# Expert work of an attention and mixture kernel cut into one-slot pieces, with copies and biases moved into the attention loop

## What was changed

- An expert use of `bank_f` takes one slot (two products of 128 x 128 for each half of the hidden width) where it took two; the steps between uses go from 2.1 to 1.12. VectorE reads half as much each time, twice as often. The last "down" goes from step 189 to 217, the second gather from 192 to 220, the second SiLU from 215 to 248.
- TensorE multiplies the identity 9 and then 8 times at the start of the prologue. The input comes in chunks of 4, 4, 8, 8 and 8 tiles, and is normalised in groups of 4, 4, 8 and 16.
- The 16 products that fold the first layer's bias move from the prologue to steps 4 to 7 of the loop; so do the filling of the scatter buffers with zeros and the copies of the second weights.
- `p_dram` holds the stabiliser's rows too and, copied inside DRAM at step 2, the high part three times, so that a unit from the third on is loaded in 8 transfers where it took 20.
- Routing of the first half: count at step 3 (was 7), assignment at 3 to 6 (was 8 to 12), scatter at 6 (was 13). A scatter waits for its own quarter of the scaled rows. Stores of the experts' output go to SP's queue.

```diff
-ROUTE_AT = (0, 16)
-COUNT_AT = (7, 23)
-SCATTER_AT = (13, 30)
-MOE_STEP = 2.1
+RANK_AT = ((0, 0, 1, 1, 2, 2), (13, 14, 15, 16, 18, 19))
+COUNT_AT = (3, 20)
+ASSIGN_AT = ((3, 4, 4, 5, 6), (21, 22, 23, 24, 26))
+BIAS_AT = 4
+SCATTER_AT = (6, 22)
+MOE_STEP = 1.12
+WARM = (9, 8)
+X_CHUNKS = ((0, 4), (4, 4), (8, 8), (16, 8), (24, 8))
+NORMS = ((0, 4), (4, 4), (8, 8), (16, 16))
...
 # SP
-            for c in range(FC):
-                sp.dma_start(w2_dram[:, :, c * D:(c + 1) * D], W2[:, c * P:(c + 1) * P, :]).then_inc(w2_kept, 16)
...
-                if g == 4:
-                    zero_z(0)
...
+                    sp.dma_start(k_ring[32 * j:32 * j + PROWS, n % 2, :].bitcast(F32), p_dram[head, 0:PROWS, tokens]
+                                 ).then_inc(kq_in[n % 2], 16)
+                    sp.dma_start(q_ring[32 * j:32 * j + KROWS, n % 2, :].bitcast(F32), p_dram[head, HI_ROW:HEAD_ROWS, tokens]
+                                 ).then_inc(kq_in[n % 2], 16)
...
+            zero_z(0)
             load_unit(1)
-            zero_z(1)
...
+                if g == 2:
+                    for row in (0, LO_ROW + DK):
+                        sp.dma_start(p_dram[:, row:row + DK, :], p_dram[:, HI_ROW:HI_ROW + DK, :]).then_inc(hi_copied, 16)
...
+                if g == SCATTER_AT[1] - 6:
+                    zero_z(1)
+                if g == SCATTER_AT[1] + 2:
+                    keep_w2()
...
 # GpSimd
-                    pool.wait_ge(z0_ready, (h + 1) * 4)
+                if i % TB == 0:
+                    pool.wait_ge(z0_ready, h * HT // TB + i // TB + 1)
...
 # TensorE
+            def keep_warm(count):
+
+                for _ in range(count):
+                    nc.tensor.matmul(bank_v[:, 0:P], ident[:, :], ident[:, :], start=True, stop=True)
...
                 if s == 3:
-                    project_biases()
+                    project_bias()
...
-                    for a in range(2 * i, 2 * i + 2):
-                        for c in range(FC):
-                            at = (a % 2) * FC + c
-                            ins = nc.tensor.matmul(bank_f[:, at * P:(at + 1) * P], w1_ring[:, q % 2, a, c * P:(c + 1) * P],
-                                                   zT[:, q % 2, a * P:(a + 1) * P], start=True, stop=True)
+                    for c in range(FC):
+                        ins = nc.tensor.matmul(bank_f[:, c * P:(c + 1) * P], w1_ring[:, q % 2, i, c * P:(c + 1) * P],
+                                               zT[:, q % 2, i * P:(i + 1) * P], start=True, stop=True)
```

More of the change, by code:

```diff
@@ L55 @@
 PART_LOADS = 4 * 4
-KQ_LOADS = PART_LOADS + 4
-XC = 8
+KQ_FIRST = PART_LOADS + 4
+KQ_LOADS = 4 * 2
+HI_ROW, LO_ROW, M_ROW = DK, 2 * DK, 4 * DK
+HEAD_ROWS = M_ROW + MPARTS
+X_CHUNKS = ((0, 4), (4, 4), (8, 8), (16, 8), (24, 8))
+NORMS = ((0, 4), (4, 4), (8, 8), (16, 16))
+WARM = (9, 8)
 VLAG = 2
@@ L102, in both @@
     def both(kind, q, t):
-        for i in range(2):
+        for i in range(4):
             t = max(t, place((kind, q, i), t) + 1 - MOE_STEP) + MOE_STEP
@@ L111, in burst @@
             g += 1
-        uses[g] = [("down", first + k, i) for k in range(2) for i in range(2)]
+        uses[g] = [("down", first + k, i) for k in range(BURST) for i in range(4)]
         at.update({what: g for what in uses[g]})
@@ L117, in timetable @@
         place(("count", h), COUNT_AT[h])
+    for part in range(4):
+        place(("bias", part), BIAS_AT + part)
     t = MOE_AT
@@ L124, in timetable @@
     t = both("up", QUADS + 1, t)
-    for k in range(2, QUADS):
+    for k in range(BURST, QUADS):
         t = both("down", k, t)
@@ L137, in timetable @@
             order[what] = len(order)
-    gather = [at["down", (h + 1) * QUADS - 1, 1] + GATHER_LAG for h in range(HALVES)]
+    gather = [at["down", (h + 1) * QUADS - 1, 3] + GATHER_LAG for h in range(HALVES)]
     return uses, at, order, gelu, gather
@@ L143 @@
 TURN_Z_AT = [AT["up", q, 0] - 1 for q in range(HALVES * QUADS)]
-SILU_AT = (GATHER_AT[0] + HT + COMBINE_LAG + 2, min(GATHER_AT[1] + HT + COMBINE_LAG + 2, STEPS))
+COMBINE_AT = [[g + 5 + 7 * i // 5 for i in range(HT)] for g in GATHER_AT]
+SILU_AT = (COMBINE_AT[0][-1] + 2, min(COMBINE_AT[1][-1] + 2, STEPS))
 Y_AT = {n: SILU_AT[0] + 2 + n for n in range(NU // 2)}
@@ L302, in build @@
         w2_kept = sem("w2_kept")
+        hi_copied = sem("hi_copied")
+        bias_in = sem("bias_in")
         logits_mm = sem("logits_mm")
@@ L343, in load_x @@
             def load_x(c):
-                sp.dma_start(x_tok[:, c * XC:(c + 1) * XC, :], x_v[:, c * XC:(c + 1) * XC, :]).then_inc(x_in[c], 16)
+                first, count = X_CHUNKS[c]
+                sp.dma_start(x_tok[:, first:first + count, :], x_v[:, first:first + count, :]).then_inc(x_in[c], 16)
             load_x(0)
@@ L369, in zero_z, with load_head, load_stabiliser @@
                     sp.dma_start(z_rows[:, a, :, :], s_tok[:, 0:SLOTS // 2, :]).then_inc(z_zeroed[h], 16)
[L371 to L384, removed]
+            def load_head(batch, first_head, j, slot, loaded):
+                head = p_dram[bass.ds(first_head + j, 1), :, bass.ds(batch * S, S)].rearrange("h r n -> (h r) n")
+                hi, both = head[HI_ROW:HI_ROW + DK, :], head[HI_ROW:HI_ROW + 2 * DK, :]
+                first = 32 * j
+                sp.dma_start(k_ring[first:first + DK, slot, :].bitcast(F32), hi).then_inc(loaded, 16)
+                sp.dma_start(k_ring[first + DK:first + 3 * DK, slot, :].bitcast(F32), both).then_inc(loaded, 16)
+                sp.dma_start(q_ring[first:first + 2 * DK, slot, :].bitcast(F32), both).then_inc(loaded, 16)
+                sp.dma_start(q_ring[first + 2 * DK:first + 3 * DK, slot, :].bitcast(F32), hi).then_inc(loaded, 16)
+            def load_stabiliser(n, j, loaded):
+                tokens = slice((n // HG) * S, (n // HG + 1) * S)
+                sp.dma_start(q_ring[32 * j + PROWS:32 * j + KROWS, n % 2, :].bitcast(F32),
+                             p_dram[(n % HG) * 4 + j, M_ROW:HEAD_ROWS, tokens]).then_inc(loaded, 16)
             for g in range(NB):
@@ L389, in _ @@
                 for part in range(PARTS):
-                    sp.dma_start(p_dram[:, part, :, tokens], parts[:, g % 2, part, :]).then_inc(parts_stored[g % 2], 16)
+                    row = (HI_ROW, LO_ROW)[part]
+                    sp.dma_start(p_dram[:, row:row + DK, tokens], parts[:, g % 2, part, :]).then_inc(parts_stored[g % 2], 16)
                 sp.wait_ge(n2_copied, g + 1)
[L392 to L400, removed]
-                if g == 4:
-                    zero_z(0)
+                sp.dma_start(p_dram[:, M_ROW, tokens], m_blk[:, g % 2, :]).then_inc(m_kept[g % 2], 16)
+                if 2 <= g < 6:
+                    if g == 2:
+                        for i in range(2):
+                            sp.wait_ge(parts_stored[i], 16 * PARTS)
+                            sp.wait_ge(m_kept[i], 16)
+                        sp.wait_ge(m_zeroed, 16)
+                        sp.wait_ge(ring_cleared, 1)
+                    load_head(0, 0, g - 2, 0, kq_in[0])
+                    load_stabiliser(0, g - 2, kq_in[0])
             for i in range(2):
@@ L426, in load_unit @@
                     sp.wait_ge(pv_done, (n - 1) * US)
-                load_heads(n // HG, (n % HG) * 4, n % 2, kq_in[n % 2])
-                load_stabiliser(n, kq_in[n % 2])
+                if n == 2:
+                    sp.wait_ge(hi_copied, 32)
+                tokens = slice((n // HG) * S, (n // HG + 1) * S)
+                for j in range(4):
+                    if n == 1:
+                        load_head(0, 4, j, 1, kq_in[1])
+                        load_stabiliser(1, j, kq_in[1])
+                        continue
+                    head = (n % HG) * 4 + j
+                    sp.dma_start(k_ring[32 * j:32 * j + PROWS, n % 2, :].bitcast(F32), p_dram[head, 0:PROWS, tokens]
+                                 ).then_inc(kq_in[n % 2], 16)
+                    sp.dma_start(q_ring[32 * j:32 * j + KROWS, n % 2, :].bitcast(F32), p_dram[head, HI_ROW:HEAD_ROWS, tokens]
+                                 ).then_inc(kq_in[n % 2], 16)
             def load_w1(q):
@@ L588, in normalise @@
             def normalise(g):
-                if g % 2 == 0:
-                    act.wait_ge(norm_ready, min(g // 2, 2) + 1)
+                if g != 3 and g <= 4:
+                    act.wait_ge(norm_ready, (1, 2, 3, 3, 4)[min(g, 4)])
                 for t in range(g * TB, (g + 1) * TB):
@@ L681, in norm1 @@
                 for t in range(count):
-                    if (first + t) % XC == 0:
-                        dve.wait_ge(x_in[(first + t) // XC], 16)
+                    for chunk, (start, _) in enumerate(X_CHUNKS):
+                        if first + t == start:
+                            dve.wait_ge(x_in[chunk], 16)
                     ins = nc.vector.bn_stats(stats[:, t, :], x_tok[:, first + t, :])
@@ L731, in keep_logits @@
                 dve.wait_ge(logits_kept, h + 1)
-            norm1(0, 0, XC)
```

(78 more changed lines are left out.)

108 lines of the change are left out of this document (54 added, 54 removed).

## The computation

```python
def reference(x, ...):
    xn = _layernorm(x)
    # attention: q = k = v
    p = einsum('bsd,ed->bse', xn, Wv) + bv            # 16 heads of 8
    scores = einsum('bhqd,bhkd->bhqk', p, p) / sqrt(8)
    s = einsum('bsd,ed->bse', softmax(scores) @ p, Wo) + bo
    # mixture of experts: top 2 of 8
    z = _layernorm(xn, ln_g, ln_b)
    probs = softmax(z @ rW + rb)
    topv, topi = top_k(probs, 2)
    w = mask(topi, topv) / sum
    hid = gelu(einsum('bth,ehf->btef', z, W1) + b1)
    outs = einsum('btef,efh->bteh', hid, W2) + b2
    g = silu(xn + sum(outs * w))
    return x + s * g
```

## Baseline

| what | value |
|---|---|
| profiled execution, its own time | 668.3 us |
| span of the profile | 666.6 us |
| granted TensorE clock, mean | 0.917 |
| TensorE busy | 585.1 us (88%) |
| ScalarE busy | 540.7 us (81%) |
| VectorE busy | 222.5 us (33%) |
| GpSimd busy | 171.3 us (26%) |
| first score matmul of the loop | 73.56 us |
| first expert matmul | 146.38 us |

### One profiled run, no edit

How to read it: one execution, slowest core, us unless ns; L and a number is a source line. 1 busy time by engine, 2 the same in 40 slices (tenths; PEclk the granted TensorE clock), 3 DMA queues, 4 the chain that set the end, 5 groups by cost and what they waited for, 6 DMA issues and landing times.

```text
span 666.6 us, 11435 instructions
## 1 busy us (share of the span) xinstructions
PE 585.1 (88%) x4002; PEld 247.6 (37%) x4002; DVE 222.5 (33%) x581; ACT 540.7 (81%) x595; POOL 171.3 (26%) x192
## 2 busy tenths in 40 slices
PE   1895599929897997999999999979979899699996
PEld 1673123213343444344444444344434332223231
DVE  5942556613232321222222231224415123321111
ACT  3533599918586889889888989898888799999995
POOL 5435007777600000000000000547300067300000
PEclk9958599959898996999999999969979899989998
DMA  7628335444754453555544453445725241312000
GB/s 217 159 73 301 96 153 165 113 102 137 180 134 110 97 114 97 122 135 137 130 111 122 124 133 91 131 124 148 190 82 160 88 102 52 89 33 58 1 10 8
DMA packets 96212, 77.15 MB, mean 116 GB/s; under 512 B 52723, under 2 KB 86918, under 8 KB 95622
## 3 DMA queue, kind: packets, MB, share of 16 engines
q1 hardware_dynamic: 90454, 62.73, 35.8%
q0 software_dynamic: 5696, 13.64, 7.0%
HBM read 53.77 MB, written 24.13 MB: 117 GB/s over the span
## 4 chain that ended last, share of the span: by engine, by line
PE 60%; ACT 14%; issue 9%; SPq 7%; DMA 4%; DVE 4%; POOL 2%; POOLq 0%; ACTq 0%; DVEq 0%
PE bank_v L1108 27%; PE pair L1096 14%; ACT exps L651 12%; PE bank_f L1150 7%; PE bank_f L1140 6%; POOL rows_in_sb L564 2%; SPq L439 1%; PE bank_f L1125 1%; DVE o_turned L908 1%; DMA rows_in_sb<-o_dram,dest_i 1%; DMA m_dram<-pre 1%; SPq L440 1%; DMA bo_bc<-in_L_attn_bo 1%; SPq L462 1%; PE pair L1027 1%
## 5 line engine op out<-in xcount | busy, mean ns | idle before, releaser
L651 ACT ACTIVATE exps<-pair 128x1024 f32<-128x1024 f32 x512 | 480.0, 1080 | 78.2 <-PE pair L1096 76.7
L1108 PE MATMUL bank_v<-exps,v_tok 128*32 128x512 f32 x2048 | 283.8, 627 | 5.7 <-DVE o_turned L908 3.3
L1096 PE MATMUL pair<-q_ring,k_ring 26*128 26x512 f32 x1024 | 176.5, 514 | 14.5 <-ACT exps L651 8.9
L1096 PEld LDWEIGHTS pair<-q_ring,k_ring 26*128 26x128 f32 x1024 | 76.2, 188 | 177.6 <-ACT exps L651 112.5
L554 POOL DMA_DIRECT2D o_dram<-o_ring x20 | 15.4, 768 | 292.2 <-DVE o_ring L950 288.7
L548 POOL DMA_INDIRECT z_dram<-pre,dest_i x64 | 63.4, 990 | 49.2 <-DVE dest_i L871 30.0
L1108 PEld LDWEIGHTS bank_v<-exps,v_tok 128*32 128x32 f32 x2048 | 41.9, 110 | 72.9 <-issue 56.9
L564 POOL DMA_INDIRECT rows_in_sb<-o_dram,dest_i x64 | 60.8, 950 | 25.5 <-issue 20.1
L1140 PE MATMUL bank_f<-zT,w_ring 128*128 128x128 f32 x320 | 48.5, 298 | 21.3 <-issue 13.2
L1150 PE MATMUL bank_f<-w_ring,pre 128*128 128x128 f32 x320 | 52.8, 315 | 10.8 <-ACT pre L631 5.2
L1140 PEld LDWEIGHTS bank_f<-zT,w_ring 128*128 128x128 f32 x320 | 40.8, 200 | 56.0 <-issue 45.1
(11 more groups left out here) (129 smaller groups left out, 296.1 us busy)
## 6 DMA issues: line engine op xcount, KB each, us to landing
w_ring<-w_dram SPq DMA_DIRECT2D x80, 192.0 KB
w_ring<-w_dram SPq DMA_DIRECT2D x80, 129.0 KB
z_dram<-s_tok SPq DMA_DIRECT2D x4, 1280.0 KB, 6.6
z_ring<-z_dram SPq DMA_DIRECT2D x80, 64.0 KB, 2.4
o_dram<-o_ring POOLq DMA_DIRECT2D x20, 256.0 KB, 3.2
p_dram<-pre SPq DMA_DIRECT2D x16, 256.0 KB, 3.2
k_ring<-p_dram SPq DMA_DIRECT2D x64, 64.0 KB
q_ring<-p_dram SPq DMA_DIRECT2D x64, 64.0 KB
```

The source lines that it names most:

```text
L651: nc.scalar.activation(exps[:, g % ES, 2 * half:2 * half + 2, :], pair[(2 * g + half) % 3][:, :, :], ACT.Exp, scale=SCALE).then_inc(exp_do ...
L1096: ins = nc.tensor.matmul(pair[h % 3][:, j % 2, :], k_ring[32 * j:32 * j + KROWS, n % 2, kt * P:(kt + 1) * P], q_ring[32 * j:32 * j + KROWS ...
L1108: ins = nc.tensor.matmul(bank_v[32 * j:32 * j + 32, :], v_tok[:, (n // HG) * KT + kt, first:first + 32], exps[:, g % ES, j, :], start=(kt ...
```

## Measured

Run time went down by 3.4%.

The changed kernel took 654.41 us (median of 4 runs: 647.5, 648.69, 660.14 and 661.36) against 670.62 us before. The ratio is 0.9657 with a 95% interval of 0.957 to 0.9744: 3.4% faster. The profiled execution took 647.5 us, its span is 645.5 us.

The account below looks back on a forecast made before the run. Bounds: TensorE at a low clock and a transfer wait in the prologue, late rows at the first expert use, TensorE mid-loop, ScalarE near the end. 13 + 11 + 2 + 3 + 5 - 4 = 30 us, so about 639 us (622 to 657).

Parts of the forecast that it names:

- five gains and one cost: Whole kernel: 13 (prologue), 11 (rows), 2 (restart), 3 (weights), 5 (spread matmul work), less 4 (first steps): 30 us.
- the prologue: Before the loop: bias products (5 us), most of a transfer wait (5 us), fuller clock (some 3 us) save 13 us.
- the restart: After the stop at the first expert use: TensorE does not restart at a low clock, 2 us more saved.
- the bias products' 4.99 us: Prologue: TensorE spends 4.99 us on the bias products; the prologue should lose them, 5 us.
- The 6.88 us wait for a transfer behind the zeros: Prologue: its last blocks wait 6.88 us for this transfer; most of the wait should go, 5 us.
- The fuller clock: Prologue: TensorE's granted clock, 0.72 before, becomes fuller and saves some 3 us.
- Rows earlier: First expert use: scatter starts about 11 us earlier, so 11 of the 13.21 us stop go.
- Weights: Waits for experts' weights, 7.9 us in all, may lose 3 us: SP issues 8 loads a unit, not 20.
- Finer uses: Matmul work spread over 28 more steps moves from a TensorE-limited to a ScalarE-limited stretch, worth about 5 us.
- Cost of the first steps: VectorE's crowded first steps, where routing delays turning the first output, and the 4 MB DRAM copies: some 4 us lost.
- The rival: Late second-half gather leaves an exposed tail; routing and DRAM copies delay first units: near 677 us; slower overall: chance 0.07.

## Review

### Why the prediction was right in direction and too large

I forecast 639 us, in a range of 622 to 657 us, from five gains and one cost; the kernel took 654.41 us. The direction and the places where the loop had stood still were right; the prologue and the restart failed, and the sizes of the others were off in both directions.

**The main cause.** The experts' rows and weights now arrive in time in the first "up" stage, in which the first half's rows are multiplied by their first weights: steps 24 to 72 of the attention loop take 104.5 us instead of 127.0, more than the whole gain of 21.1 us between the two spans (33 of the stage's 40 slots lie in this stretch now, where all 40 did). The largest single part is the list of transfers that SP issues. With every unit (16 steps of the loop) loaded in 20 transfers again, and the copies inside DRAM that make 8 possible left out, the span was 656.2 us instead of 645.5: half of the gain. With the expert work in two-slot pieces every 2.1 steps again, the time behind the first expert product was 505.8 us instead of 496.6 (511.9 before). With the 20 loads it was 502.8. So 9.2 and 6.2 us stand beside the 15.3 us gained there; no kernel had both put back, so that they add up is not shown. The first expert product itself comes 6.0 us earlier.

**Prologue, 13 us expected, 1.7 measured: the step that failed.** I took the bias products' 4.99 us as removed. They were moved onto another stretch that TensorE limits: four times 1.05 us in steps 4 to 7, and steps 4 to 8 took 9.8 us instead of 7.2, with TensorE busy throughout in both. With these products alone put back, the kernel's ratio to before was 0.9646, the same as the changed kernel's 0.9657. The 6.88 us wait for a transfer behind the zeros did go, but VectorE's order made a new one: the statistics of the last 16 tiles stand behind the first block's copy, and TensorE stood idle for 6.5 us. With these two lines alone exchanged the longest such wait was 3.2 us and the loop started 4.9 us earlier, and lost it again to the clock. How much of the 4.9 us is the order is not shown, because the clock in the prologue differed too. The fuller clock for which I had put 3 us, with no sum behind it, did not come: 0.67 instead of 0.72 between 40 and 60 us. In the eight profiles the two earliest first score products, at 64.48 us (bias products put back) and 66.99 us (statistics early), are those with the highest granted clock from 30 to 60 us, 0.77 and 0.78, and the latest, at 74.36 us (both put back), is that with the lowest, 0.61. What sets this clock stays open. The warming products had no lasting effect that shows, though no kernel left them out: two kernels with the same prologue had 1.00 and 0.81 granted between 10 and 20 us, and first score products at 71.86 and 71.57 us.

**Rows earlier, 11 us expected, 8.5 measured.** My sum did not come out: four steps of 1.8 us are 7.2 us, not 11; the last part of the assignment moved by six steps, which makes 10.8. The first half's indices came 9.8 us earlier (their last instruction began at 88.02 instead of 97.78 us), and the stop before the first expert product went from 13.21 to 4.72 us. The rest is SP again: it issued the copies of the second weights until 130.8 us and the load of the rows only at 135.77. With the first half routed at the old steps the stop was 8.9 us in a profile whose loop ran at a low clock (0.68 in steps 0 to 24) and came late to it; at the pace of the kernel before it would have been 13.5 us, an estimate from the 48.9 us between indices and first expert product there and the 35.4 us between indices and stop before. With 20 loads a unit it was 10.1 us. So the gain there needs both, the earlier routing and the shorter list.

**Restart, 2 us expected: this failed too.** I had written that TensorE would not restart at a low clock after the stop. It did. A step's eight value products in the changed kernel, whose first expert product is at 140.37 us:

```profile
142.22 1.94 PE L1154 MATMUL bank_v<-exps,v_tok 128*32 128x512 f32 x8
...
145.73 1.07 PE L1154 MATMUL bank_v<-exps,v_tok 128*32 128x512 f32 x8
```

In the kernel before, with the first expert product at 146.38 us:

```profile
149.09 1.53 PE L1108 MATMUL bank_v<-exps,v_tok 128*32 128x512 f32 x8
...
150.98 1.06 PE L1108 MATMUL bank_v<-exps,v_tok 128*32 128x512 f32 x8
```

The products were at full speed again 5.4 us behind the first expert product, before the change 4.6 us behind it: the term gave nothing.

**Weights, 3 us expected: too small.** The waits for weights went from 7.9 to 0.9 us, 7 and not 3. I priced a wait by its length alone. In the kernel with two-slot pieces a wait of 2.9 us was followed by some 9 us at half clock, and the 8 steps around it took 7.2 us more than in the changed kernel. The term should have been worked out from SP's list: 6 us for a quad (four slots) and 7.5 us for a unit's loads leave nothing over in 16 steps.

**Finer uses, 5 us expected.** Behind step 72 they are worth nothing in sum: with two-slot pieces the stretch to step 184 took 9.4 us more and the rest 10.5 us less. I had counted the late steps as a stretch that ScalarE limits, where more work for TensorE costs nothing. TensorE had no room there: steps 200 to 208 took 14.5 us before and take 16.6 us now. A stretch behind the last expert product before, and the same 20 us now, at the last of the moved products (length, busy us of PE, PEld, DVE, ACT and POOL, granted clock, DMA share, GB/s):

```profile
540.00:560.00 20.00, 19.91 (x140) 6.22 (x138) 8.02 (x23) 20.00 (x23) 15.10 (x16) 1.00 0.37 86
```

```profile
540.00:560.00 20.00, 20.00 (x158) 8.04 (x154) 5.02 (x15) 19.09 (x21) 0.00 (x0) 1.00 0.44 121
```

TensorE was all but full there (19.91 of 20 us), and with the work moved there it is the limit (20.00 us, ScalarE 19.09). The two-slot pieces' 9.2 us come from the stretch to step 72 (10.2 us more there, with all 40 slots of the stage in it), where their weights came late again. A reason that I had not named may be the step between uses, 2.24 steps for two slots instead of 2.1, which leaves SP more time. Whether the slower pace or the finer cut does it was not separated.

**Cost of the first steps, 4 us: the right size, in part for another reason.** Steps 0 to 24 took 4.2 us more. VectorE's routing delayed the first turned output by little (TensorE waited 0.5 us for it). The bias products' steps 4 to 8 make 2.6 of the 4.2 us; in steps 8 to 16, about 1 us longer, the granted clock was 0.90 and not 1.00. That their move back would have saved these 2.6 us is not shown: with the bias products back in the prologue steps 0 to 24 took 50.2 us, at a granted clock of 0.84.

**The rival.** I had named a late second gather with an exposed tail as the way to a slower kernel, near 677 us, a number with no sum behind it. The last stretch did grow by 7.0 us, but 22 more of the 80 "down" slots lie in it as well as the gather, and no run separated them. No tail was exposed: from the last exponential to the end of the span it is 8.5 us, 8.3 before.

### What to carry to other kernels

Count what the engine that issues the transfers does per step, as one counts an engine's arithmetic: 20 loads a unit instead of 8 cost this kernel 10.7 us without moving more bytes into the rings, and a stop of TensorE can be followed by a stretch at half clock that costs more than the wait (7.2 us for a wait of 2.9). Work that is moved is not removed: look at what limits the place it goes to, and put it where that engine idles. A lead gained early is lost if the next thing on the path, here the rows behind a queue of other transfers, doesn't come earlier too: with the bias products back in the prologue the loop started 7.4 us earlier, and the first expert product came 2.4 us earlier.

### What the runs showed of the hardware that was not expected

**VectorE stood still while GpSimd filled a buffer.** The first group of statistics was cut from 8 tiles to 4 and began 1.3 us earlier, and its result came at the same time (11.91 us, before 11.96). VectorE's timeline of the changed kernel:

```profile
4.52 0.38 DVE L723 BATCH_NORM_AGGREGATE mv<-rows_in_sb 128x2 f32<-128x6 f32 x4
4.93 4.77 DVE L725 TENSOR_SCALAR veps<-mv 128x4 f32<-128x4 f32 x1
9.74 0.17 DVE L706 TENSOR_SCALAR rstd<-veps 128x4 int32<-128x4 int32 x1
```

and GpSimd's:

```profile
5.26 1.00 POOL L563 MEMSET v_tok<- 128x512 f32 x1
6.11 3.57 POOL L565 MEMSET s_tok<- 128x4096 f32 x1
```

An operation on four columns, whose like takes 0.17 us, took 4.77 us and ended at 9.70 us, with GpSimd's fill (9.68 us). Before the change it took 2.46 us, from 7.25 us to the same end. The Trainium skill, "SBUF — State Buffer", section "Who interferes with whom", says that this kind of VectorE operation can need the pair of ports that it shares with GpSimd, and that the loser then blocks fully; the two common ends agree with that, and no run here moved the fill to prove it.

**TensorE stayed at half clock though it was busy.** With the statistics of the last 16 tiles made ahead of the first block's copy, TensorE was busy for 35.87 of the 37 us from 67 to 104 us, at a granted clock of 0.50 all the time; in the changed kernel the clock was full 9 us after the loop's start, with one stretch at half clock from 91 to 94 us. The Trainium skill, "TensorE: Matmul & The Clock Gate", section "What's actually happening", says that the start of one and the same kernel varies from run to run in how many products are slow. The traces here agree: the kernel with two-slot pieces, whose work up to step 23 is the changed kernel's, took 54.8 us for steps 0 to 24 at a granted clock of 0.76, the changed kernel 49.4 us at 0.89. The cost is not small: in the eight profiles steps 0 to 8 took 15.6 to 26.8 us.
